# Register loads without bounds, and reads of results that wait for a computed number of slots

## The chip, the cores and the metric

The kernel runs on one core of a Trainium2 chip. The metric is the device time of one execution in microseconds (us). A core has a matrix engine (PE), a vector engine (DVE), a scalar engine (ACT), a general engine (POOL) and a queue engine (SP), each with an instruction stream of its own that is worked off in order. They wait for each other by semaphores. DMAs are issued by SP, ACT or POOL.

## The reference

`x` has 32 batches of 128 tokens with 128 features. A modulated attention gives `z`; then each token goes to the two of eight experts with the highest logits; the experts' results are weighed, added to `z`, normalised, and added to `x`.

```python
kx = modulated_linear(x, s, k_aff_w, k_aff_b, k_w, k_b).reshape(B, N, 16, 8)
A = softmax(einsum('bnhd,bnjd->bnhj', kx, kx) / sqrt(8))
z = modulated_linear(einsum('bnhj,bnjd->bnhd', A, kx).reshape(B, N, F), s, o_aff_w, ...)

topk_vals, topk_idx = jax.lax.top_k(z @ Wr.T + br, 2)
topk_w = softmax(topk_vals)
for e in range(8):
    cw = sum(topk_w * (topk_idx == e), axis=-1)
    out = out + cw[:, None] * (gelu(z @ W1[e].T + b1[e]) @ W2[e].T + b2[e])
return x + layernorm(out + z) * ln_w + ln_b
```

## The kernel before

The 32 batches are worked off as `C` = 8 chunks of `J` = 4 batches (512 tokens). For each chunk DVE makes the attention scores and sums (`scores`, `attend`), PE transposes and projects, and DVE picks two experts a token (`choose`) and ranks the tokens of each expert (`place`, from PE's counting matmuls of `ranks`, line 794 on). POOL then scatters each token's row to a DRAM buffer `xs` (`scatter`, line 317, eight indirect DMAs a chunk), in which each expert has a region of its own; 128 rows of a region are a tile.

The tiles are worked off in up to `K` = 71 slots. A tile gets a slot when it is full, the rest at the end; DVE writes after each chunk a list (`list_slots`) which tells of each slot its expert and its tile (`slot_tab`). Slot n is loaded by SP (`load_slot`, lines 230 to 246): it waits for the list and the scatter, loads the tile's number from `slot_tab` to a register, issues the DMA of 128 rows to `xg`, loads the expert's number to a register, and issues the DMA of that expert's first weights. The last chunk opens slots 49 to 70, 22 in number. PE transposes a slot's rows (`tokens_in`, with a register load of the expert on line 815), multiplies up (`up`, line 825) and down (`down`, line 839), ACT copies and applies the gelu, and POOL scatters the result rows to a second DRAM buffer `yd` (`results_out`, line 323), which signals one of `NY` = 4 semaphores `y_out[n % 4]` by 16 when it has landed. In PE's written order the slots' steps stand between the attention's steps, eight slots a chunk (`places`).

SP's order is: the first loads, all 71 `load_slot`, then `results_in` for the chunks 0 to 7 (512 KB each from `yd` to `av`), then `store`. `results_in(c)` waits until 63 slots have landed for chunks 0 to 6, and until all 71 have landed for chunk 7:

```python
last = K if c == C - 1 else TOP * J * (C - 1) + E - 1
for u in range(NY):
    sp.wait_ge(y_out[u], 16 * len(range(u, last, NY)))
```

DVE, after the last lists, adds a bias to the residual (`shift_residual`, line 663), and then `combine` takes the chunks in order (`total`, lines 672 to 679, then `inverse_deviations`, then `finish`, lines 698 and 701).

Of the kernel before, what the change touches and what calls it, by code (L numbers as in the profile page):

```python
# [17 lines left out]

def adaln_ffn(nc, x, xt, heads, small, w1s, w2t, norm, b2, out):  # L20

# [6 lines left out]
    f32, i32, u32, bf16 = mybir.dt.float32, mybir.dt.int32, mybir.dt.uint32, mybir.dt.bfloat16  # L30
    ALU, ACT, AX = mybir.AluOpType, mybir.ActivationFunctionType, mybir.AxisListType
# [3 lines left out]
    E, Q = w2t.shape[1], w2t.shape[2]  # L35
# [3 lines left out]
    J = 4  # L39
    C = B // J  # L40
# [11 lines left out]
    DEMOD_EPS, LN_EPS = 1e-8, 1e-12  # L52
    SCALE = 1.0 / math.sqrt(D)
    NOWHERE = 1.0

    def known(r):

# [25 lines left out]
    with ExitStack() as ctx:  # L83
        def sb(name, shape, dt=f32):
            return ctx.enter_context(nc.sbuf_tensor(name, shape, dt))
# [58 lines left out]
        found = sb("found", [128, 2])  # L144
        slotno = sb("slotno", [128, LISTS, 2])
        slot_tab = sb("slot_tab", [128, LISTS, 2], i32)
        W1B = FF + Q
        xg = sb("xg", [128, NX, W])
        yb = sb("yb", [128, NY, F])
# [13 lines left out]
        def up_weights(n):  # L163
# [3 lines left out]
            m = n if n < LATE else n - len(late)  # L167
            return w1b[:, m % NB], m - NB

        spare = kT[:, :, :].rearrange("p j n -> p (j n)")  # L170
        stats = spare[:, 0:6 * B].rearrange("p (b k) -> p b k", k=6)
        mv = spare[:, 6 * B:8 * B].rearrange("p (b k) -> p b k", k=2)
# [12 lines left out]
        def tiles(p):  # L185
# [5 lines left out]
                 "dif_ready", "prob_ready", "av_ready", "o_ps", "oT_ready", "z_ps", "zT_ready", "zt_ps", "z_ready",  # L191
                 "lg_ps", "gap_ready", "th_ready", "picked_ready", "rank_ps", "placed", "aimed", "weighed",
                 "slots_ready", "xg_ps", "xgT_ready", "h_ps", "h_ready", "y_ps", "y_ready",
                 "res_in", "x_shifted", "dev_ready", "scaled", "fin_ready", "out_done", "dve_chain"]
        s = {n: sem(n) for n in names}
        xT_in = [sem(f"xT_in{n}") for n in range(2)]
        scattered = [sem(f"scattered{c}") for c in range(C)]
# [7 lines left out]
        with nc.Block() as block:  # L205
            @block.sync
            def _(sp):
                def load(dst, src, done):
                    sp.dma_start(dst, src).then_inc(done, 16)  # L209

                load(head_sb[:, :], heads, s["heads_in"])
                load(small_sb[:, :], small, s["small_in"])
                load(norm_sb[:, :], norm, s["norm_in"])
                load(b2_sb[:, :], b2, s["b2_in"])
                load(x_in[:, 1], xt[:, J:2 * J], xT_in[1])

                sp.wait_ge(s["fill_set"], 1)
                rows = fill[:, :, :].rearrange("p r f -> p (r f)")
                whole = xs.rearrange("(p r) f -> p (r f)", p=128)
                for n in range(0, TILES * W, FILL * W):  # L220
                    m = min(FILL * W, TILES * W - n)
                    load(whole[:, n:n + m], rows[:, 0:m], s["filled"])
                load(w2T[:, :, :, :], w2t, s["w2_in"])
                load(xall[:, :, :], x, s["res_in"])
                sp.wait_ge(s["b2_split"], 1)
                load(b2d, b2s[:, :, :], s["b2_kept"])
                sp.wait_ge(s["b2_kept"], 16)
                load(b2p[0:P, :, :], b2d.rearrange("e a f -> a e f"), s["b2_placed"])

                def load_slot(n):  # L230

                    p, r = home(n)
                    sp.wait_ge(s["slots_ready"], r + 1)
                    sp.wait_ge(scattered[chunk_of(r)], 16 * TOP * J)
                    if n >= NX:
                        sp.wait_ge(y_out[(n - NX) % NY], 16 * ((n - NX) // NY + 1))
                    tile = sp.value_load(slot_tab[p:p + 1, r, 1:2], min_val=0, max_val=TILES - 1)  # L237
                    load(xg[:, n % NX], xs[bass.ds(tile * 128, 128), :], xg_in[n % NX])
                    expert = sp.value_load(slot_tab[p:p + 1, r, 0:1], min_val=0, max_val=E - 1)  # L239
                    weights, used = up_weights(n)  # L240
                    if used is None:
                        sp.wait_ge(s["s_ready"], C)
                        sp.wait_ge(s["av_ready"], C * J)
                    elif used >= 0:
                        sp.wait_ge(s["h_ready"], used + 1)
                    load(weights, w1s[bass.ds(expert * F, F), :], w1_in[n % NX])

                def results_in(c):

                    if c == 0:  # L250
                        sp.wait_ge(s["o_ps"], J * (C + 1))
                    last = K if c == C - 1 else TOP * J * (C - 1) + E - 1
                    for u in range(NY):
                        sp.wait_ge(y_out[u], 16 * len(range(u, last, NY)))
                    rows = yd[c * 128 * J * TOP:(c + 1) * 128 * J * TOP, :]
                    load(yg[:, c], rows.rearrange("(p j t) f -> p j t f", j=J, t=TOP), y_in[c])

                def store(c):
                    sp.wait_ge(s["fin_ready"], c + 1)
                    load(out[:, c * J:c * J + J], res[:, c], s["out_done"])  # L260

                for n in range(K):
                    load_slot(n)
                for c in range(C):
                    results_in(c)
                for c in range(C):
                    store(c)
                for u in range(NY):
                    sp.wait_ge(y_out[u], 16 * len(range(u, K, NY)))
                sp.wait_ge(s["out_done"], 16 * C)  # L270

            @block.gpsimd
            def _(pool):
# [12 lines left out]
                GP.iota(iota_e[:, :], [[1, E]], base=0, channel_multiplier=0, **exact)  # L286
                GP.iota(region[:, :], [[CAP * 128, E]], base=0, channel_multiplier=0, **exact)
                GP.iota(full[:, 0], [[CAP, E]], base=0, channel_multiplier=0)
                target = zrow[:, :, :, F].bitcast(i32).rearrange("p (c j) t -> p c j t", j=J)
                for c in range(C):  # L290
                    GP.iota(target[:, c], [[TOP, J], [1, TOP]], base=c * 128 * J * TOP, channel_multiplier=J * TOP)
# [209 lines left out]
            def _(dve):  # L501
# [137 lines left out]
                def list_slots(n):  # L639

                    u = n % 2
                    both = full[:, n:n + 2].rearrange("p a e -> p (a e)")
                    link(V.tensor_tensor(out=counted[:, :, :],
                                         in0=both.unsqueeze(1).broadcast_to([128, E, 2 * E]),
                                         in1=earlier[:, :, :, :].rearrange("p k a e -> p k (a e)"), op=ALU.mult))
                    link(V.tensor_reduce(out=first[:, n + 1], in_=counted[:, :, :], axis=AX.X, op=ALU.add))
                    V.tensor_tensor(out=tile_gap[:, 1 - u, 1:1 + E], in0=full[:, n], in1=first[:, n + 1],
                                    op=ALU.subtract)
                    link(V.tensor_tensor(out=tile_gap[:, u, 1 + E:1 + 2 * E], in0=full[:, n], in1=first[:, n + 1],
                                         op=ALU.subtract))  # L650
                    link(V.tensor_tensor(out=change[:, 1], in0=tile_gap[:, u, 1:1 + 2 * E],
                                         in1=tile_gap[:, u, 0:2 * E], op=ALU.subtract))
                    since = first[:, n:n + 2].rearrange("p a e -> p (a e)").unsqueeze(1).broadcast_to([128, 2, 2 * E])
                    link(V.scalar_tensor_tensor(out=chosen[:, :, :], in0=since, scalar=slotno[:, n, 1:2],
                                                in1=change[:, :, :], op0=ALU.is_le, op1=ALU.mult))
                    link(V.tensor_reduce(out=found[:, :], in_=chosen[:, :, :], axis=AX.X, op=ALU.add))
                    V.tensor_tensor(out=slot_tab[:, n], in0=found[:, :], in1=slotno[:, n], op=ALU.add
                                    ).then_inc(s["slots_ready"], 1)

                def shift_residual(c):  # L660
                    if c == 0:
                        dve.wait_ge(s["res_in"], 16)
                    V.tensor_tensor(out=xall[:, c * J:c * J + J], in0=xall[:, c * J:c * J + J],
                                    in1=lnb.unsqueeze(1).broadcast_to([128, J, F]), op=ALU.add
                                    ).then_inc(s["x_shifted"], 1)
# [66 lines left out]
                complete_last()  # L732
                list_slots(C - 1)
                list_slots(C)
                for c in range(C):
                    shift_residual(c)
                combine()
# [2 lines left out]
            def _(pe):  # L740
# [68 lines left out]
                def tokens_in(n):  # L809
                    p, c = home(n)  # L810
                    pe.wait_ge(xg_in[n % NX], 16 * (n // NX + 1))
                    if n:
                        pe.wait_ge(s["xgT_ready"], n)
                    transpose(pxg, xg[:, n % NX, 0:F]).then_inc(s["xg_ps"], 1)
                    expert_of[n] = pe.value_load(slot_tab[p:p + 1, c, 0:1], min_val=0, max_val=E - 1)

                def up(n):
                    u = n % 2
# [105 lines left out]
```

## Time and profile before

| | us |
|---|---|
| median of three runs | 380.67 (379.96 to 381.6) |
| the profiled execution | 381.71 |
| its span, first to last instruction | 380.0 |
| busy: PE / DVE / ACT / POOL | 263.6 / 272.3 / 221.4 / 171.3 |

DVE is busy over 90% of nearly every stretch up to two thirds of the span, then idle for some 65 us, and busy to the end. In the chain that ended last DVE has 34%, PE 24%, "issue" 12% and SP's queue 10%. Busy shares are averages over stages: the scores of the chunks (to about 258 us), the last slots (to about 340 us) and the combination are bound by different engines. In the rows below a wait shows as idle time in square brackets, with what ended it; "issue" is time in which an engine waited for nothing that the profile shows; SPq and PEldq are sequencers, whose instructions aren't counted as busy.

### The profile page before, as it was taken

How to read it: one execution, taken by the hardware profiler on the slowest of the kernel's cores; microseconds unless marked ns; L12 is line 12 of the kernel's file. 1: busy time of each engine (PE TensorE's matmuls, PEld its weight loads, DVE VectorE, ACT ScalarE, POOL GpSimd, SP SyncE). 2: the span in 40 equal slices, each digit the busy share in tenths (PEclk: the TensorE clock that was granted, in tenths of full speed). 3: DMA queues.
4: the chain of work that ended last, by engine and by line, in shares of the span. 5: the costliest groups of instructions: out<-in, count | busy, mean ns of one | idle time of the engine just before them, and what ended most of it. 6: DMA issues, size and time to landing. Idle time of an engine off the chain costs nothing.

```text
span 380.0 us, 7562 instructions
## 1 busy us (share of the span) xinstructions
PE 263.6 (69%) x2022; PEld 235.0 (62%) x2022; DVE 272.3 (72%) x499; ACT 221.4 (58%) x649; POOL 171.3 (45%) x168
## 2 busy tenths in 40 slices
PE   4125724755759988988997997799787999891000
PEld 2005604645648986976995997698677888791000
DVE  3679999999999989988998995942900000019996
ACT  3342351454468599588689756748563676670632
POOL 6000008308408736855874872786773444443000
PEclk9999955866958999999999998999998999996555
DMA  6999994101156176136527515623755666686016
GB/s 239 405 420 415 412 423 191 43 35 37 54 149 170 44 181 167 48 88 165 128 64 169 155 50 121 170 74 93 186 147 141 172 167 167 158 265 257 31 34 187
DMA packets 35219, 62.90 MB, mean 166 GB/s; under 512 B 5389, under 2 KB 18911, under 8 KB 34923
## 3 DMA queue, kind: packets, MB, share of 16 engines
q1 hardware_dynamic: 29851, 52.11, 45.4%
q0 software_dynamic: 4320, 8.47, 6.3%
q10 hardware_dynamic: 1008, 1.84, 1.4%
q8 instruction: 19, 0.31, 0.4%
q14 instruction: 21, 0.17, 0.2%
HBM read 34.33 MB, written 28.52 MB: 165 GB/s over the span
## 4 chain that ended last, share of the span: by engine, by line
DVE 34%; PE 24%; issue 12%; SPq 10%; ACT 10%; DMA 5%; POOL 3%; ACTq 0%; POOLq 0%
DVE av L574 8%; PE pH L825 6%; DVE prod L538 5%; PE pY L839 5%; SPq L209 5%; DVE SF L540 4%; PE pO L771 4%; PE pZ L771 4%; SPq L237 3%; SPq L239 3%; DMA xg<-xs 2%; ACT h L423 2%; DVE kT L676 2%; POOL xs L317 2%; DVE av L673 1%
## 5 line engine op out<-in xcount | busy, mean ns | idle before, releaser
L317 POOL DMA_INDIRECT xs<-zrow,row_x x64 | 78.9, 1233 | 96.6 <-DVE zrow L605 78.0
L323 POOL DMA_INDIRECT yd<-yb,xg x71 | 86.6, 1220 | 77.1 <-ACT yb L431 53.8
L839 PE MATMUL pY<-w2T,h 128*128 x568 | 76.9, 279 | 6.6 <-ACT yb L431 4.4
L423 ACT ACTIVATE h<-pH,w1b 128x128 f32<-128x128 f32 x224 | 64.6, 380 | 23.6 <-PE pH L825 23.6
L839 PEld LDWEIGHTS pY<-w2T,h 128*128 128x128 f32 x568 | 70.6, 195 | 9.1 <-issue 9.1
L574 DVE TENSOR_TENSOR av<-pair 128x2048 f32<-128x2048 f32 x32 | 71.2, 2287 | 0.3
L825 PE MATMUL pH<-xgT,w1b 128*128 128x128 f32 x448 | 65.7, 293 | 7.2 <-issue 3.7
L825 PEld LDWEIGHTS pH<-xgT,w1b 128*128 128x128 f32 x448 | 58.5, 204 | 13.5 <-issue 10.9
L672 DVE TENSOR_TENSOR av<-av 128x512 f32<-128x512 f32 x8 | 5.3, 668 | 64.8 <-DMA av<-yd 64.6
L771 PE MATMUL pO<-ident,av 128*128 128x128 f32 x256 | 35.8, 301 | 8.5 <-DVE av L574 8.5
L538 DVE TENSOR_TENSOR prod<-pX,pair 128x4608 f32<-128x4608 f32 x8 | 39.6, 4952 | 2.8 <-ACT pair L376 2.8
L540 DVE TENSOR_REDUCE SF<-prod 128x576 f32<-128x4608 f32 x8 | 39.6, 4954 | 0.3
L771 PEld LDWEIGHTS pO<-ident,av 128*128 128x128 f32 x256 | 32.9, 157 | 9.8 <-issue 6.5
L771 PE MATMUL pZ<-ident,av 128*128 128x128 f32 x256 | 32.4, 282 | 0.0
L431 ACT ACTIVATE yb<-pY,xg 128x128 f32<-128x128 f32 x71 | 27.7, 390 | 4.9 <-PE pY L841 4.9
L771 PEld LDWEIGHTS pZ<-ident,av 128*128 128x128 f32 x256 | 30.3, 148 | 0.1
L744 PE MATMUL pG<-ident,xg 128*128 128x128 f32 x71 | 20.7, 292 | 10.9 <-DMA xg<-xs 7.3
L395 ACT ACTIVATE oT<-pO,style 128x128 f32<-128x128 f32 x16 | 5.9, 368 | 30.2 <-PE pO L771 30.2
L415 ACT COPY xgT<-pG 128x128 f32<-128x128 f32 x71 | 19.6, 276 | 5.3 <-PE pG L744 5.2
L494 ACT ACTIVATE av<-av,kT 128x128 f32<-128x128 f32 x32 | 12.5, 480 | 16.4 <-DVE kT L692 16.4
L754 PE MATMUL pX<-xT,small_sb 128*128 128x512 f32 x16 | 13.2, 923 | 11.4 <-DVE SF L540 11.2
L744 PEld LDWEIGHTS pG<-ident,xg 128*128 128x128 f32 x71 | 10.1, 142 | 17.6 <-DMA xg<-xs 9.3
(135 smaller groups left out, 364.9 us busy)
## 6 DMA issues: line engine op xcount, KB each, us to landing
xs<-fill SPq DMA_DIRECT2D x21, 780.0 KB, 13.2
w1b<-in_w1s_dram SPq DMA_DIRECT2D x56, 258.0 KB, 2.9
xg<-xs SPq DMA_DIRECT2D x71, 65.0 KB, 2.4
av<-yd SPq DMA_DIRECT2D x8, 512.0 KB, 6.9
prod<-in_w1s_dram SPq DMA_DIRECT2D x8, 258.0 KB, 2.8
w2T<-in_w2t_dram SPq DMA_DIRECT2D x1, 2048.0 KB, 24.9
xall<-in_x_dram SPq DMA_DIRECT2D x1, 2048.0 KB, 28.9
out_dram<-av SPq DMA_DIRECT2D x8, 256.0 KB, 2.2
```

What stands on the lines that cost most here:

```text
L317: GP.indirect_dma_start(xs, index, zrow[:, c * J + j, t, :], None).then_inc(scattered[c], 16)
L323: GP.indirect_dma_start(yd, index, yb[:, n % NY, :], None, bounds_check=C * 128 * J * TOP - 1, oob_is_err=False).then_inc(y_out[n % NY], 16)
L415: A.copy(xgT[:, n % 2], pxg).then_inc(s["xgT_ready"], 1)
L423: last = A.activation(h[:, n % 2, q], pH[n % 2][:, 128 * q:128 * q + 128], ACT.Gelu, bias=weights[:, FF + q:FF + q + 1])
L431: A.activation(yb[:, n % NY], py, ACT.Copy, scale=xg[:, n % NX, F + 1:F + 2]).then_inc(s["y_ready"], 1)
L538: link(V.tensor_tensor(out=prod[:, :, :, :], in0=tiles(pX).unsqueeze(2).broadcast_to([128, J, R, F]), in1=window(c % 2, 0, J, R), op=ALU.m ...
L540: V.tensor_reduce(out=SF[:, :, 0, :, 0:R].rearrange("p j h s -> p j s h"), in_=prod[:, :, :, :].rearrange("p j r (h d) -> p j r h d", d=D) ...
L574: V.tensor_tensor(out=av[:, j].rearrange("p s (h d) -> p s h d", d=D), in0=p, in1=v, op=ALU.mult).then_inc(s["av_ready"], 1)
L744: return PE.transpose(dst, src, ident[0:n, 0:n])
L771: last = PE.matmul(tiles(pOZ[j % 2])[:, j], av[:, j, d], ident[:, :], start=d == 0, stop=d == H - 1, is_transpose=True)
L825: last = PE.matmul(pH[u][:, 128 * q:128 * q + 128], weights[:, 128 * q:128 * q + 128], xgT[:, u], start=True, stop=True)
L839: PE.matmul(py, h[:, u, q], w[:, bass.ds(expert * (Q * F) + q * F, F)], start=q == 0, stop=False)
```

## The change

The register loads of lines 237, 239 and 815 lose their bounds `min_val` and `max_val`. DVE gets a function `count_needed`, which works out for each chunk after how many slots its last row is computed, and from that the value that each of the four semaphores has to reach. SP loads 16 of these values to registers, with bounds, after the last slot, and the reads of chunks 0, 4, 6 and 7 wait for them; the reads of chunks 1, 2, 3 and 5 have no wait of their own. POOL writes one more constant (`turn_of`) at the start. The new buffers `holds`, `shift` and `slot_of` lie in `SF`, which is free by then.

```diff
-                    tile = sp.value_load(slot_tab[p:p + 1, r, 1:2], min_val=0, max_val=TILES - 1)
+                    tile = sp.value_load(slot_tab[p:p + 1, r, 1:2])
...
-                    expert = sp.value_load(slot_tab[p:p + 1, r, 0:1], min_val=0, max_val=E - 1)
+                    expert = sp.value_load(slot_tab[p:p + 1, r, 0:1])
...
-                    if c == 0:
-                        sp.wait_ge(s["o_ps"], J * (C + 1))
-                    last = K if c == C - 1 else TOP * J * (C - 1) + E - 1
                     for u in range(NY):
-                        sp.wait_ge(y_out[u], 16 * len(range(u, last, NY)))
+                        if c in until:
+                            sp.wait_ge(y_out[u], until[c][u])
...
                 for n in range(K):
                     load_slot(n)
+                sp.wait_ge(s["o_ps"], J * (C + 1))
+                sp.wait_ge(s["needs_ready"], 1)
+                until, done = {}, 0
+                for c in (C // 2 - 1, C - 3, C - 2, C - 1):
+                    until[done] = [sp.value_load(landed[0:1, c, u:u + 1], min_val=16,
+                                                 max_val=16 * len(range(u, K, NY))) for u in range(NY)]
+                    done = c + 1
...
+                def count_needed():
+
+                    link(V.tensor_scalar(out=last_row[:, :, :], in0=base[:, :, :], scalar1=127.0, scalar2=None,
+                                         op0=ALU.add))
+                    link(V.tensor_scalar(out=last_tile[:, :, :], in0=last_row[:, :, :], scalar1=7, scalar2=None,
+                                         op0=ALU.logical_shift_right))
+                    link(V.tensor_tensor(out=shift[:, :, :], in0=first[:, 1:LISTS + 1], in1=full[:, 0:LISTS],
+                                         op=ALU.subtract))
+                    every = [128, C, LISTS, E]
+                    link(V.tensor_tensor(out=holds[:, :, :, :],
+                                         in0=full[:, 1:LISTS + 1].unsqueeze(1).broadcast_to(every),
+                                         in1=last_tile[:, :, :].unsqueeze(2).broadcast_to(every), op=ALU.is_ge))
+                    link(V.scalar_tensor_tensor(out=holds[:, :, :, :], in0=holds[:, :, :, :], scalar=-FAR,
+                                                in1=shift[:, :, :].unsqueeze(1).broadcast_to(every),
+                                                op0=ALU.mult, op1=ALU.add))
+                    link(V.tensor_reduce(out=slot_of[:, :, :], in_=holds[:, :, :, :].rearrange("p c r e -> p c e r"),
+                                         axis=AX.X, op=ALU.min))
+                    link(V.tensor_tensor(out=slot_of[:, :, :], in0=slot_of[:, :, :], in1=last_tile[:, :, :],
+                                         op=ALU.add))
+                    link(V.tensor_reduce(out=needed[:, :], in_=slot_of[:, :, :], axis=AX.X, op=ALU.max))
+                    link(V.tensor_tensor(out=through[:, :, :], in0=needed[:, :].unsqueeze(2).broadcast_to([128, C, NY]),
+                                         in1=turn_of[:, :].unsqueeze(1).broadcast_to([128, C, NY]), op=ALU.add))
+                    link(V.tensor_scalar(out=rounds[:, :, :], in0=through[:, :, :], scalar1=2, scalar2=None,
+                                         op0=ALU.logical_shift_right))
+                    V.tensor_scalar(out=landed[:, :, :], in0=rounds[:, :, :], scalar1=16.0, scalar2=None, op0=ALU.mult
+                                    ).then_inc(s["needs_ready"], 1)
...
                 list_slots(C - 1)
                 list_slots(C)
+                count_needed()
                 for c in range(C):
                     shift_residual(c)
...
-                    expert_of[n] = pe.value_load(slot_tab[p:p + 1, c, 0:1], min_val=0, max_val=E - 1)
+                    expert_of[n] = pe.value_load(slot_tab[p:p + 1, c, 0:1])
```

## Rows read from the trace of the kernel before

**Rows 1.** The chain that ended last, 281 to 377 us: start us, us, what

```profile
281.89 2.36 DMA xs<-zrow,row_x
...
285.02 0.33 SPq L209
285.70 0.15 SPq L239
286.17 0.33 SPq L209
...
287.33 0.33 SPq L209
...
335.29 0.33 SPq L209
335.77 0.35 issue
336.11 4.03 DMA av<-yd
340.16 0.70 DVE av L672
...
361.52 0.59 DVE av L672
...
376.60 0.69 DVE av L701
```

**Rows 2.** Waits of SP's queue: engine line <- releaser: us in total, times, longest us

```profile
SPq L254 <- DMA yd<-yb,xg: 9.4, 1, 9.4
```

**Rows 3.** Register instructions by line: count, min/median/max ns, first and last start us

```profile
L237 SPq TENSOR_LOAD <-slot_tab x71: 262/268/470, 71.9 to 333.4; - x71
L237 SPq FUSED_REGOPS  x71: 152/152/178, 72.4 to 333.7; - x71
L237 SPq SEQ_ASSERT  x71: 18/18/37, 72.6 to 333.9; - x71
...
L209 SPq FUSED_REGOPS  x142: 46/46/51, 72.7 to 335.1; - x142
...
L815 PEldq FUSED_REGOPS  x71: 146/151/165, 76.7 to 337.3; - x71
```

**Rows 4.** Last slots: stretch; busy us (count) of PE, PEld, DVE, ACT, POOL; clock, DMA

```profile
284.30:336.00 51.70, 45.42 (x364) 42.05 (x364) 0.00 (x0) 31.62 (x121) 21.63 (x22) 0.97 0.63 162
```

**Rows 5.** Timeline of one round of the middle: start us, us, instruction [idle before <-releaser]

```profile
200.02 1.22 DVE L555 TENSOR_REDUCE mx<-SF 128x64 f32<-128x1024 f32 x1 [0.80 <-ACT SF L386]
...
201.07 1.13 PE L825 MATMUL pH<-xgT,w1b 128*128 128x128 f32 x8 [0.47 <-issue]
...
203.37 0.17 DVE L613 TENSOR_TENSOR base<-pR,base 128x8 f32<-128x8 f32 x1 [0.87 <-PE pR L804]
```

**Rows 6.** Timeline: SP's issues that open two chunks of slots, and DVE's following wait

```profile
229.64 0.33 SPq L209 DMA_DIRECT2D xg<-xs  x1
...
260.69 0.33 SPq L209 DMA_DIRECT2D xg<-xs  x1
...
265.64 0.17 DVE L613 TENSOR_TENSOR base<-pR,base 128x8 f32<-128x8 f32 x1 [3.44 <-PE pR L804]
```

**Rows 7.** POOL's issues beside DVE's work (timeline), and DVE's idle before the combination

```profile
242.48 8.90 DVE L574 TENSOR_TENSOR av<-pair 128x2048 f32<-128x2048 f32 x4
245.94 1.86 POOL L317 DMA_INDIRECT xs<-zrow,row_x  x1 [0.30 <-issue]
...
270.71 4.90 DVE L663 TENSOR_TENSOR xall<-xall,norm_sb 128x512 f32<-128x512 f32 x8
...
273.14 1.50 POOL L317 DMA_INDIRECT xs<-zrow,row_x  x1 [0.30 <-issue]
276.79 0.97 POOL L317 DMA_INDIRECT xs<-zrow,row_x  x1 [0.30 <-issue]
...
L672 DVE TENSOR_TENSOR av<-av 128x512 f32<-128x512 f32 x8 | 5.3, 668 | 64.8 <-DMA av<-yd 64.6
```

## What the change does to the time, worked out beforehand

> **What bounds the kernel now.** I read the chain of work that ended last first, from its end backwards. From 340.16 to the last instruction VectorE (DVE) combines the eight chunks without a pause, some 37 us of fixed work, so the span ends a fixed time after that start. What it starts on is the first read of results (`av<-yd`), issued at 336.11 and 4.03 us on its way. What holds that read back is SyncE's queue: from 285.02 to 335.62 the chain is SP itself, 44 loads of 22 slots, one after another [rows 1]. One slot takes 287.33 - 285.02 = 2.31 us, although SP waits for nothing in it. The reader is to see that SP is the bound by its own instructions, not by data.
>
> Next I asked what SP's queue waits for. On line 254, where the results are awaited, there is one wait of 9.4 us; it is the last one, for all 71 slots ahead of chunk 7's read [rows 2]. The other line 254 waits cost nothing: at 335.7 the 63 slots had long landed. Chunk 7 is wanted by DVE at 361.52 only [rows 1], so the 9.4 us are hidden as well. So reading "when a worked-out number has landed" removes two waits on which nothing hangs. With the reference's inputs I worked out the routing: the numbers are 59 for chunks 0 to 3, 60 for 4 and 5, 61 for 6 and 67 for 7 (one expert gets 119 of 8192 rows, and its only tile comes late).
>
> SP, last stretch: 22 slots x 2 loads x 0.25 = 11.0 us less, from 284.3 on. What is late next? PE is busy 45.4 of the 51.7 us of this stretch [rows 4], so the slots' end can't come forward by more than about 6 us; but the first read wants 59 slots, 12 fewer than all, and neither PE's end nor the last landing is on the path.
>
> SP and PE before that. In the middle of the kernel the chain goes round ACT, PE and DVE, and DVE has idle of 0.80 and 0.87 us in a round [rows 5]. A comparison counts only where PE restarts after waiting: at 201.07 the up matmul stands 0.47 us behind the transpose, for "issue", because the register load of line 815 lies between. PE's comparison is 151 ns [rows 3], so 0.25 us of the 0.47 go. The same stall stands on the chain in three rounds (this is one of three): 0.75 us. Elsewhere PE's sequencer runs ahead and the comparison is covered by queued matmuls; without that cover it would be 8 x 0.25 = 2 us a chunk. SP's load opens a chunk of slots on the chain twice, at 229.64 and 260.69 [rows 6]; the second reaches DVE through the rank matmuls, where it sits idle 3.44 us. Each gives 0.25. Sum of the middle: 1.25 us; bounds 0 and, if all of DVE's idle in four rounds went, about 1.25 + 4.
>
> **The part that costs: the new registers.** Between the last slot and the first read SP now makes 16 register loads, and these carry bounds. Each is 268 + 152 + 18 ns with three gaps of 0.04, 0.56 us: 16 x 0.56 = 9.0 us. The first read stands behind all of them, also behind those for chunks 4 to 7. Its four waits are against registers, a form that the trace doesn't show. From below they cost what waits on constants cost (nothing visible, 0.35 us "issue" ahead of the read stays [rows 1]); from above, each costs as much as a load, 4 x 0.56 = 2.2 us. I take 0.2, being nearest to a wait that is satisfied. The two other waits ahead of the loads (`o_ps`, `needs_ready`) have long been met.
>
> **DVE's count.** Eleven instructions stand behind the last slot list and before the residual shift, so they delay no list. Three have 576 elements a partition; from the 512-element shift (4.90 us for eight, 0.61 each) [rows 7] they are 0.69 each, and eight small ones about 0.2 each [rows 6]: 3.7 us, and the 64.6 us in which DVE waits for `av<-yd` hide them [rows 7] (without that cover it would be 3.7 on the path). But POOL is issuing the last chunk's scatters then, back to back, and SP's last stretch starts when these land [rows 1]. While DVE shifted the residual, two of POOL's steps took 1.50 instead of 0.97 us; while it did `av`, 1.86 [rows 7]. So 4.9 us of work with two SBUF inputs cost 1.1 us, 0.2 per us; beside `av` it is 0.9 in 2.2, 0.4 per us. The count has some 2 us of such work: 0.4 to 0.8, and from above two whole steps at 0.9, 1.8; from below nothing. I take 0.5. [...] The one added `iota` on POOL delays the fills of `xs` by its own length; the first to need them is the first chunk's scatter, far behind: nothing.
>
> **The sum.** -1.25 (middle) + 0.5 (scatters) - 11.0 (SP's 22 slots) + 9.0 (16 loads) + 0.2 (register waits) = -2.55. The profiled execution took 381.71 us with a span of 380.0, 1.04 above the median of the three runs; it would take 379.2, and the median 380.67 - 2.55 = 378.1.
>
> **Rivals.** (1) More from the middle. If the comparison lies on PE's path beyond the three stalls, the rounds shorten until DVE is the bound: 4 us more, 374.1. For it: DVE's idle is of just this kind. Against it: in between, PE is busy with no gap to win. 0.12. (2) Slower: the 152 ns are not comparison alone. The address operation behind it takes 46 ns; if 106 of the 152 ns are waiting for the loaded value, the next instruction will wait instead, and a load gives back 0.25 - 0.106 = 0.144. Then 44 x 0.144 = 6.3 us stand against 9.0 + 0.2 + 0.5, with 0.7 from the middle: +2.7, 383.4. It decides from a saving below 0.20 us a load on. Against it: PE's comparison takes the same 151 ns although it is another engine with a longer load. 0.12. (3) Register waits or new loads dearer than taken: with 4 x 0.56 for the waits the gain shrinks to 0.5, 380.1: no change. With scatters at 1.8 as well it is 381.4. 0.20. (4) The change doesn't do what it says: an unbounded load brings another check, so that SP's stretch stays; then + 9.0 + 0.2 + 0.5, 390. The diff shows nothing that would put it there. 0.03.
>
> **How the numbers follow.** Forecast 378.1 with 0.53, its own range 376.5 to 379.8 (middle 0 to 2, scatters 0 to 1, 16 loads half a microsecond either way). About 0.5%, 1.9 us, is what a measurement of this kernel can tell from no change, so faster means under 378.8. Of the forecast's 0.53 some 0.40 lie there and 0.13 within; with rival 1, faster 0.52; within: 0.13 + 0.18 of rival 3 = 0.31; slower: rivals 2 and 4 and a tail of 3, 0.17. The range for 8 in 10 runs from 374.5 to 382.0: it leaves out most of rivals 2 and 4 and the lower end of 1.
>
> **What would show it.** After the change the comparisons and assertions of lines 237, 239 and 815 are gone, and a slot of the last stretch takes 1.8 us on SP. SP is through with its slots some 12 us earlier, and then stands in 16 loads for 9 us; the first read goes out at about 333.5, and DVE begins at 337.6. No wait stands on results before chunk 7. If the address operation grows from 46 to 150 ns, rival 2 is right. If DVE's idle in a round falls by more than 0.6 us, rival 1. If POOL's steps after 272 are longer than 1.5 us for more than four of them, the scatters cost more than taken. I am wrong at the root if the first read doesn't leave directly behind the last of the 16 loads.

## The result: slower, and where the time came from

The changed kernel takes 392.85 us (median of four runs, 390.51 to 393.82) against 380.31 for the kernel before: a ratio of 1.032, 95% interval 1.026 to 1.038. I had forecast 378.1 and a range up to 382.0.

The page of after shows at once that something other than the forecast's path has become long. The first lines are the chain of waits by engine, the others two of the costliest groups (busy us, mean ns | idle before, releaser):

```profile
PE 50%; DVE 24%; ACT 12%; issue 9%; DMA 2%; POOL 2%; ACTq 0%; SPq 0%; POOLq 0%
...
L887 PE MATMUL pY<-w2T,h 128*128 x568 | 97.5, 299 | 10.5 <-ACT yb L451 6.0
L887 PEld LDWEIGHTS pY<-w2T,h 128*128 128x128 f32 x568 | 78.8, 193 | 25.7 <-issue 16.8
```

PE had 24% of the chain and has 50%; SP's queue had 10% and has none. The weight loads of the down matmuls, line 887 (839 before), have idle time of 25.7 us before them, 16.8 of it "issue"; in the page of before it was 9.1:

```profile
L839 PEld LDWEIGHTS pY<-w2T,h 128*128 128x128 f32 x568 | 70.6, 195 | 9.1 <-issue 9.1
```

The timeline of SP's issues in after (start us, us, instruction) says when the time was lost:

```profile
269.68 0.33 SPq L223 DMA_DIRECT2D xg<-xs  x1
...
296.48 0.33 SPq L223 DMA_DIRECT2D xg<-xs  x1
...
335.59 0.33 SPq L223 DMA_DIRECT2D w1b<-in_w1s_dram  x1
345.55 16.23 SPq L223 DMA_DIRECT2D av<-yd  x8
```

| event | before [rows 1, 6] | after | later by |
|---|---|---|---|
| SP opens the slots of chunk 7 (slot 41) | 260.69 | 269.68 | 9.0 |
| SP opens the last stretch (slot 49) | 285.02 | 296.48 | 11.5 |
| SP is through with its slots | 335.62 | 335.92 | 0.3 |
| the first read leaves | 336.11 | 345.55 | 9.4 |
| DVE's combination starts | 340.16 | 349.07 | 8.9 |
| span ends | 380.0 | 388.8 | 8.8 |

These are two single executions: before's (381.71 us) lies above all four of its timed runs, after's (390.51) is the fastest of its four. They are 8.8 us apart where the medians are 12.5 apart, and no trace shows where the other 3.7 lie.

So SP did give back 11.2 us in the last stretch and spent 9.4 of them on the 16 loads, both nearly as forecast. The loss is the first 11.5 us, in the middle of the kernel, where I had expected a gain of 1.25. The register instructions of after show the cause (count, min/median/max ns):

```profile
L863 PEldq TENSOR_LOAD <-slot_tab x71: 297/304/487, 76.2 to 360.5; - x71
...
L887 PEldq FUSED_REGOPS  x568: 37/108/186, 87.2 to 368.7; - x190
...
L887 PEldq SEQ_ASSERT  x284: 18/18/24, 87.5 to 368.6; - x142
...
L889 PEldq FUSED_REGOPS  x142: 37/105/173, 89.1 to 369.1; - x142
L889 PEldq SEQ_ASSERT  x71: 18/18/18, 89.3 to 369.0; - x71
```

The load of line 863 (815 before) is alone now: its comparison and assertion are gone. But line 887 has 284 assertions, four a slot, and line 889, the bias, has 71, one a slot; both have twice as many register operations as in before. There the same lines (839 and 841) had one operation for each address, no assertion, and the comparison and assertion stood at the load:

```profile
L815 PEldq FUSED_REGOPS  x71: 146/151/165, 76.7 to 337.3; - x71
L815 PEldq SEQ_ASSERT  x71: 18/18/24, 76.9 to 337.5; - x71
```

```profile
L839 PEldq FUSED_REGOPS  x284: 46/46/51, 87.1 to 342.6; - x142
```

```profile
L841 PEldq FUSED_REGOPS  x71: 46/46/46, 87.6 to 342.8; - x71
```

```profile
L887 PEldq FUSED_REGOPS  x8: 37/105/173, 301.9 to 303.5; - x8
L887 PEldq SEQ_ASSERT  x4: 18/18/18, 302.1 to 303.4; - x4
```

```profile
L889 PEldq FUSED_REGOPS  x2: 37/105/173, 303.6 to 303.9; - x2
L889 PEldq SEQ_ASSERT  x1: 18/18/18, 303.8 to 303.8; - x1
```

```profile
L839 PEldq FUSED_REGOPS  x4: 46/46/46, 305.2 to 305.6; - x4
```

```profile
L841 PEldq FUSED_REGOPS  x1: 46/46/46, 305.7 to 305.7; - x1
```

At the bias of that slot stand one operation of 37 ns and one of 173; of all 142 of line 889, too, half are 37 and half 173, since the median, 105, is the mean of the least and the greatest. Each address costs 173 ns of comparison, 18 of assertion and 37 of address operation in after, and 46 ns in before. From the first assertion to the fifth are 303.8 - 302.1 = 1.7 us in after, from the first address operation to the fifth 305.7 - 305.2 = 0.5 in before: with gaps 0.42 us a use against 0.12, so 0.30 more. Of the DMA addresses that SP forms from its undeclared registers none is compared: line 223 has one operation for each of 142 addresses, and no assertion:

```profile
L223 SPq FUSED_REGOPS  x142: 46/46/55, 72.4 to 335.4; - x142
```

### The profile page after: what moved, and what is told of

It reads as the page before. It is cut to its first block, busy times and chain, and to the rows that moved or that the text cites. A ratio compares the mean times of both kernels' runs of the same rounds, so it can differ in the third digit from the quotient of the medians.

```text
span 388.8 us, 7899 instructions
## 1 busy us (share of the span) xinstructions
PE 294.2 (76%) x2022; PEld 247.1 (64%) x2022; DVE 277.6 (71%) x510; ACT 224.9 (58%) x649; POOL 171.0 (44%) x169
## 4 chain that ended last, share of the span: by engine, by line
PE 50%; DVE 24%; ACT 12%; issue 9%; DMA 2%; POOL 2%; ACTq 0%; SPq 0%; POOLq 0%
PE pY L887 18%; PE pH L873 14%; DVE av L594 7%; DVE prod L558 5%; PE pZ L819 5%; PE pO L819 4%; DVE SF L560 4%; ACT av L514 3%; PE pG L792 2%; PE pY L889 2%; ACT L443 2%; ACT pair L410 1%; ACT L410 1%; ACT h L443 1%; DVE SF L576 1%
## 5 line engine op out<-in xcount | busy, mean ns | idle before, releaser
L343 POOL DMA_INDIRECT yd<-yb,xg x71 | 85.7, 1207 | 103.3 <-ACT yb L451 79.0
L887 PE MATMUL pY<-w2T,h 128*128 x568 | 97.5, 299 | 10.5 <-ACT yb L451 6.0
L887 PEld LDWEIGHTS pY<-w2T,h 128*128 128x128 f32 x568 | 78.8, 193 | 25.7 <-issue 16.8
L873 PEld LDWEIGHTS pH<-xgT,w1b 128*128 128x128 f32 x448 | 57.6, 201 | 12.8 <-issue 12.8
L451 ACT ACTIVATE yb<-pY,xg 128x128 f32<-128x128 f32 x71 | 26.7, 376 | 26.1 <-PE pY L889 26.1
L802 PE MATMUL pX<-xT,small_sb 128*128 128x512 f32 x16 | 12.7, 889 | 11.4 <-DVE SF L560 11.2
L435 ACT COPY xgT<-pG 128x128 f32<-128x128 f32 x71 | 18.8, 264 | 0.1
L889 PE MATMUL pY<-b2p,ones_b 128*128 x71 | 16.2, 229 | 0.3
L374 ACT ACTIVATE zT<-pZ,small_sb,demod 128x128 f32<-128x128 f32 x32 | 12.0, 456 | 6.0 <-PE pZ L827 6.0
```

What stands on the lines that cost most here:

```text
L343: GP.indirect_dma_start(yd, index, yb[:, n % NY, :], None, bounds_check=C * 128 * J * TOP - 1, oob_is_err=False).then_inc(y_out[n % NY], 16)
L451: A.activation(yb[:, n % NY], py, ACT.Copy, scale=xg[:, n % NX, F + 1:F + 2]).then_inc(s["y_ready"], 1)
L873: last = PE.matmul(pH[u][:, 128 * q:128 * q + 128], weights[:, 128 * q:128 * q + 128], xgT[:, u], start=True, stop=True)
L887: PE.matmul(py, h[:, u, q], w[:, bass.ds(expert * (Q * F) + q * F, F)], start=q == 0, stop=False)
L889: PE.matmul(py, ones_b[:, :], bias[:, bass.ds(expert * F, F)], start=False, stop=True).then_inc(s["y_ps"], 1)
```

## Experiments

Two theories were to be told apart first: A, the loss is these comparisons on PE; B, it comes from the computed reads (DVE's count, the registers, the waits). Three parts of the change can be made one by one: SP's loads without bounds, PE's load without bounds, the computed reads.

**PE alone** (`e2_pe_alone`):

```diff
# the kernel before
-                    expert_of[n] = pe.value_load(slot_tab[p:p + 1, c, 0:1], min_val=0, max_val=E - 1)
+                    expert_of[n] = pe.value_load(slot_tab[p:p + 1, c, 0:1])
```

> The kernel before with the bounds of PE's register load taken away and nothing else. Theory A: the middle gets about 11.8 us longer, as in after, and the last 22 slots go at PE's 2.95 us a slot instead of SP's 2.31; the 63rd slot lands about 349 and DVE's combination begins at about 352 instead of 340: 392 us (390 to 395). Theory B: no change or a little faster, 379 to 381 us.

Measured in a single run: 396.41 us, against 380.97 for before on the same chip. SP opens the last stretch at 296.10, practically as in after. One line, and the smallest of the three parts by its purpose, makes the whole loss and more. It is 1.4 us above my band: the first read leaves at 350.55, and the combination begins at 353.95 instead of the 352 I had worked out.

**All but PE** (`e1_pe_bounds_back`):

```diff
# the changed kernel
-                    expert_of[n] = pe.value_load(slot_tab[p:p + 1, c, 0:1])
+                    expert_of[n] = pe.value_load(slot_tab[p:p + 1, c, 0:1], min_val=0, max_val=E - 1)
```

> The changed kernel, with the bounds of PE's register load (line 815 of before) put back; SP's loads stay without bounds and the reads stay behind the 16 registers. Theory A: the loss is PE's. A register without bounds is compared at each place where it addresses a matmul operand, five times a slot (about 0.30 us of sequencer time more each), instead of once at the load. Then this kernel gives the forecast without PE's share: against before -0.5 (SP opens two chunks of slots) -11.2 (22 slots on SP) +9.5 (the 16 loads, as the trace of after has them) +0.1 = -2.1, 378.2 us. Theory B: the loss comes from the computed reads (DVE's count, the registers, the waits against them), and PE is slow because its data come late. Then this kernel stays slow, 390 us or more.

Measured: 377.11 us, 0.990 of before (0.986 to 0.993). The comparison is back at the load, and the lines of the uses have none, only 284 and 71 address operations of 46 ns (lines 863, 887 and 889):

```profile
L863 PEldq SEQ_ASSERT  x71: 18/18/28, 76.2 to 331.0; - x71
```

```profile
L887 PEldq FUSED_REGOPS  x284: 46/46/51, 87.2 to 336.2; - x142
```

```profile
L889 PEldq FUSED_REGOPS  x71: 46/46/46, 87.7 to 336.3; - x71
```

Theory B is out; with PE's bounds back the kernel lands 1.0 us from the forecast of 378.1. That it lands so near is in part luck: it is 3.9 us below before on its own chip, where the sum without PE's share has 1.8. In its trace the last stretch opens at 281.63 (285.02 in before), takes 41.1 us (50.6), so 9.5 less and not 11.0, and the first read leaves 9.75 us behind SP's last slot.

**SP alone** (`e3_sp_alone`) and **the computed reads alone** (`e4_reads_alone`):

```diff
# e3: the kernel before
-                    tile = sp.value_load(slot_tab[p:p + 1, r, 1:2], min_val=0, max_val=TILES - 1)
+                    tile = sp.value_load(slot_tab[p:p + 1, r, 1:2])
...
-                    expert = sp.value_load(slot_tab[p:p + 1, r, 0:1], min_val=0, max_val=E - 1)
+                    expert = sp.value_load(slot_tab[p:p + 1, r, 0:1])
# e4: the changed kernel with the bounds of all three slot loads put back
```

> The kernel before with the bounds of SP's two register loads a slot taken away and nothing else; the reads wait for 63 and 71 landed slots as before. Theory A (SP's queue is the bound of the last stretch, and PE's pace of 2.0 us a slot lies just behind it): -0.5 for the two openings and -11.2 for 22 slots; the first read leaves at about 324.5, and the 63rd slot has landed at about the same time: 369 us (368 to 371). A rival: without SP's bound the slots' own pace (PE, landing of results) ends last and the read waits for the 63rd slot: 372 to 374 us, with a wait of 3 us or more on line 254 for the first read.

> The kernel before with the computed reads alone (DVE's count, 16 register loads with bounds, reads waiting against registers); the slot loads of SP and PE keep their bounds. Theory A: the 16 loads stand on the path in full, DVE's count and the waits cost nothing: 380.3 + 9.5 = 389.8 us. Theory B: the same 9.5 and on top the count's share in the scatters, up to 1.8 us: 391 us or more. If instead the reads leave early because fewer slots are wanted: under 380 us.

Measured: e3 371.43 us, 0.976 of before (0.973 to 0.979); e4 387.94 in a single run, 7.0 above before on the same chip. So on the kernel before the computed reads cost rather than gain, and the part that gains is SP's alone. In e3 theory A was 2.4 us too hopeful: SP's waits for results, and the first read behind SP's last slot load, show the rival at work in part (waits: us in total, times, longest; then the timeline):

```profile
SPq L254 <- DMA yd<-yb,xg: 14.4, 2, 11.8
```

```profile
322.70 0.33 SPq L209 DMA_DIRECT2D w1b<-in_w1s_dram  x1
325.84 15.58 SPq L209 DMA_DIRECT2D av<-yd  x8
```

SP is through at 323.03 and waits 14.4 - 11.8 = 2.6 us for the 63rd slot. In these runs that wait comes up where PE paces the slots and SP is ahead of it: by the same two columns it is 2.9 us in e2, 4.9 in e8 and 7.5 in e9 (both below), while before, after and e5 have none for their first read. In e4, where SP is slower (through at 333.78), there is no wait (the 63rd slot's scatter began at 325.60), and the loads stand in the path bare:

```profile
333.45 0.33 SPq L223 DMA_DIRECT2D w1b<-in_w1s_dram  x1
343.11 1.78 SPq L223 DMA_DIRECT2D av<-yd  x4
```

From 333.78 to 343.11 are 9.3 us. That e4's time rose by 7.0 and not 9.5 fits a difference in the middle: up to the last lists e4 has the order of before, yet it opens slot 41 at 258.90 where the profiled execution of before does at 260.69. That execution has a pause of some 2 us (DVE's wait for the ranks at 236.47 was 3.30 us; in e1, e3 and e4 it is 0.89 to 1.09). Differences to it in the middle are therefore some 2 us too favourable to the others; against e4, which opens the last stretch at 282.70, after's loss there is 296.48 - 282.70 = 13.8 us rather than 11.5. Whether the other executions of before have the pause too isn't shown; e4's single run doesn't settle it.

**No comparison on PE at all** (`e5_pe_known`). The range is declared here without a check at run time:

```diff
# e3_sp_alone
-                    expert_of[n] = pe.value_load(slot_tab[p:p + 1, c, 0:1], min_val=0, max_val=E - 1)
+                    expert_of[n] = nc.s_assert_within(pe.value_load(slot_tab[p:p + 1, c, 0:1]), 0, E - 1,
+                                                      skip_runtime_bounds_check_because="...")
```

> SP's slot loads without bounds as in e3_sp_alone, reads waiting on the constants 63 and 71; PE's register is declared to lie within its bounds with no comparison at run time, neither at the load nor at the five uses. Theory A (PE's loss lay in the comparisons at the uses; the one at the load costs 0.25 us where PE restarts after a wait): against e3_sp_alone 0.75 us less in the middle, and 0.1 to 0.25 us a slot less in the last stretch, where the 63rd slot ends last there: 2 to 4 us, 368.5 us (367.5 to 370). If the comparison at the load is covered throughout, the same as e3_sp_alone, 371.4.

Measured: the load of line 815 has no comparison and no assertion, and each address (lines 840 and 842) is one operation of 46 ns:

```profile
L840 PEldq FUSED_REGOPS  x284: 46/46/46, 87.3 to 331.6; - x142
```

```profile
L842 PEldq FUSED_REGOPS  x71: 46/46/46, 87.8 to 331.7; - x71
```

The time is 367.82 us, 0.964 of before (0.960 to 0.969), the fastest kernel of this study, 3.6 us below e3 (which ran on another chip; before's medians there are 381.64 and 380.97). Slot 41 opens at 256.31 instead of e3's 258.11: the middle gains 1.8 us, more than the 0.75 I had worked out, since DVE's wait for the mirrored scores shrinks too (0.51 instead of 0.81 us in the round at 199). The first read leaves right behind SP's last load, at 320.86; the 63rd slot is there. The bounds are no guard any more: the declaration rests on the list that DVE writes.

**How many comparisons** (`e8_one_use_unbounded`, `e9_three_uses_unbounded`):

```diff
# e5_pe_known; "loose" is the same register, undeclared
-                    PE.matmul(py, ones_b[:, :], bias[:, bass.ds(expert * F, F)], start=False, stop=True
+                    PE.matmul(py, ones_b[:, :], bias[:, bass.ds(loose * F, F)], start=False, stop=True
# e9 besides, for q = 0 and 1 of four
-                        PE.matmul(py, h[:, u, q], w[:, bass.ds(expert * (Q * F) + q * F, F)], ...)
+                        PE.matmul(py, h[:, u, q], w[:, bass.ds(loose * (Q * F) + q * F, F)], ...)
```

> e5_pe_known with the unbounded register at one of the five uses (the bias matmul), so one comparison a slot at a use. PE's sequencer needed 2.88 us a slot with five comparisons, one after another, in after's trace; each is 0.30 us. With one it needs about 1.7 us a slot, less than the 2.0 us of the matmuls themselves: Theory A expects no change beyond 1 us against e5_pe_known. If each comparison stands on the path by itself, whatever their number: 22 x 0.3 us in the last stretch and some 2 us in the middle, 6 us or more slower.

> The same with three of the five uses unbounded. PE's sequencer then needs 2.88 - 2 x 0.30 = 2.28 us a slot, more than the matmuls' 2.0. Theory A (a step: free until the sequencer needs longer than the matmuls, then 0.3 us a slot for each further comparison): 0.3 us a slot in the last stretch, 14 slots of it up to the 63rd, 4 us, and 1 to 2 us in the middle: 5 to 6 us slower than e5_pe_known. If each comparison costs by itself: 18 us or more slower.

Measured: e8 372.16 us, 0.976 of before (0.969 to 0.982), 4.3 above e5; e9 380.87, 0.999 of before (0.995 to 1.002), 13.1 above e5. Both readings missed: one comparison isn't free, and three cost 13, between the 6 and 18 that were offered. The assertions of the 71 slots are 71 in e8 (line 844) and 142 + 71 in e9 (lines 842 and 844). The pace of the slots is to be read from the same 20 us (300 to 320) of each kernel; the first number after the length is PE's busy time, with the count of its matmuls, of which a slot has 18. In the order e5, e3, e8, e9, after:

```profile
300.00:320.00 20.00, 20.00 (x181) 19.73 (x181) 0.00 (x0) 15.43 (x61) 9.70 (x11) 1.00 0.72 195
```

```profile
300.00:320.00 20.00, 19.40 (x170) 18.49 (x169) 0.00 (x0) 14.16 (x55) 9.11 (x10) 1.00 0.74 193
```

```profile
300.00:320.00 20.00, 19.48 (x169) 18.57 (x168) 0.00 (x0) 14.32 (x56) 8.84 (x9) 1.00 0.80 208
```

```profile
300.00:320.00 20.00, 18.53 (x149) 16.96 (x147) 0.00 (x0) 12.51 (x48) 7.87 (x8) 1.00 0.73 199
```

```profile
300.00:320.00 20.00, 18.60 (x123) 15.19 (x123) 0.00 (x0) 11.63 (x42) 6.27 (x7) 1.00 0.80 204
```

| kernel | comparisons a slot on PE | us a slot, 18 x 20 / count |
|---|---|---|
| e5 | none | 1.99 |
| e3 | one, at the load | 2.12 |
| e8 | one, at a use | 2.13 |
| e9 | three, at uses | 2.42 |
| after | five, at uses | 2.93 |

The granted clock is 1.00, full speed, in all five. Where the one comparison stands made no difference here (2.12 us a slot at the load, 2.13 at a use). The first costs 0.14 us a slot, the next two 0.15 each, the last two 0.25 each. With none, PE is busy all the time (20.00 us of 20); with five, the last down matmuls of a slot start at the pace of their address operations: in the slots from 296 to 340 the fourth weight's stand 0.39 to 0.48 us behind the third's, and the bias's 0.42 to 0.56 behind the fourth's. Five uses of 0.42 us are 2.1 of the 2.93 us. My step ("free until the sequencer needs longer than the matmuls") was too sharp. The small cost of one comparison is an average: from one slot's transpose to the next, e3 and e8 take by turns 1.96 to 2.08 and 2.24 to 2.40 us, where e5 takes 1.96 to 2.12. So nearly a whole comparison is paid at every second slot and next to nothing at the others; why they alternate isn't shown.

**The computed reads once more**, on kernels without comparisons on PE: four loads for the first read alone (`e6_first_read_computed`), and the whole change (`e10_after_pe_known`).

```diff
# e6: the changed kernel with PE's range declared as in e5, and
-                for c in (C // 2 - 1, C - 3, C - 2, C - 1):
+                for c in (C // 2 - 1,):
...
                         if c in until:
                             sp.wait_ge(y_out[u], until[c][u])
+                        elif c >= C // 2:
+                            last = K if c == C - 1 else TOP * J * (C - 1) + E - 1
+                            sp.wait_ge(y_out[u], 16 * len(range(u, last, NY)))
# e10: the changed kernel with PE's range declared as in e5, all 16 loads kept
```

> e5_pe_known with DVE's count and the computed wait for the first four chunks' reads alone: four register loads with bounds instead of 16; chunks 4 to 6 wait for 63 slots, chunk 7 for 71. In e3_sp_alone the first read waited 2.6 us for the 63rd slot after SP had nothing left to do; 59 slots have landed by then. Four loads cost 4 x 0.55 = 2.2 us. Theory A: 0.4 us gained or nothing against e5_pe_known (within 1 us of it). If the number to wait for were what matters: 2 us or more faster than e5_pe_known.

> The changed kernel whole, but PE's register is declared to lie within its bounds, so that no comparison is made on PE at run time, neither at the load nor at the uses. Theory A: what is left of the change against e5_pe_known is the computed reads alone. Their 16 loads with bounds (0.55 us and more each, 9.4 us in the trace of after) stand between SP's last slot and the first read; the read leaves at about 330.3 instead of 320.9, and no wait on results stands ahead of it: 367.8 + 9.4 = 377 us, less about 1 us for reads that no longer meet the slots' loads: 376 us (375 to 377.5). If the computed numbers were worth something: under 372 us.

Measured: e6 369.89 us, 0.970 of before (0.963 to 0.976), 2.1 above e5 with overlapping intervals; e10 374.79, 0.983 (0.977 to 0.989), 7.0 above e5. For e6 I had expected to be within 1 us of e5: I took e3's wait of 2.6 us for the 63rd slot as there to be saved, and e5 has no such wait, so e6's four loads stand bare (322.57 to 325.10 in its trace). Here, where SP's own instructions end last, the computed number was worth nothing, and its four registers cost about the 2.5 us that they took (2.1 by the medians). In e10 the read stands behind the 16 loads (318.87 to 328.32 are 9.4 us):

```profile
318.54 0.33 SPq L223 DMA_DIRECT2D w1b<-in_w1s_dram  x1
328.32 3.80 SPq L223 DMA_DIRECT2D av<-yd  x8
```

e10 came out 1.2 us better than expected, just outside the range; SP was through with its slots 1.8 us earlier than in e5. In e5's last stretch two of SP's DMA issues take 0.92 and 1.99 us (at 291.91 and 313.49) where most take 0.33; e10's longest take 0.54 and 0.61. Why an issue takes longer isn't shown.

Where PE is slow it is otherwise. In e2 and in after PE works off the slots at nearly the same times, but e2's first read waits for the 63rd slot and leaves 5 us later than after's (345.55), which waits for a computed number, 59 by my routing. After's 63rd slot is scattered only when its first read has gone (e2's read, then POOL in after):

```profile
350.55 22.36 SPq L209 DMA_DIRECT2D av<-yd  x8
```

```profile
346.90 0.98 POOL L343 DMA_INDIRECT yd<-yb,xg  x1 [1.92 <-ACT yb L451]
```

In e2 the read leaves 3.9 us after that slot's scatter (346.64); with constants the changed kernel's first read would by that have left at about 350.8, an estimate. So there the computed numbers let it go sooner, 16 loads and all. How much of this reaches the end isn't shown: after's median is 3.6 us below e2's single run, but SP's loads differ too, and the changed kernel with constants was not run.

## Why the prediction was wrong

**The step that failed** is PE's, in "SP and PE before that". I wrote that of the 0.47 us "0.25 go" because PE's comparison is 151 ns, and took what becomes of the loaded register for granted. The rows of before showed one comparison a slot and, on the line of the matmuls, one address operation at each of its four uses; I costed the place where the bounds stand and didn't go to the places where the register is used: their cost stood at nothing in the sum, without a reason. The 0.25 us themselves did go; in the same place of a round in after the up matmul stands 0.22 us behind the transpose, no longer 0.47:

```profile
208.30 1.13 PE L873 MATMUL pH<-xgT,w1b 128*128 128x128 f32 x8 [0.22 <-issue]
```

**SP's last stretch** held: -11.0 by the sum; from 285.02 to 335.62 were 50.6 us, from 296.48 to 335.92 are 39.4, so -11.2. In e1, e3 and e5 it is less, the stretch takes 41.0 to 41.3, and one DMA issue of SP in it 1.60 to 1.99 us instead of 0.33; in e8 and e10 it takes 39.3. Rival 2 (the comparison only waits for the loaded value) is out: the address operation stayed at 46 ns.

**The 16 loads** held: 9.0 by the sum; 335.97 to 345.37 are 9.4. Line 280 in after:

```profile
L280 SPq TENSOR_LOAD <-landed x16: 261/268/439, 336.0 to 344.9; - x16
L280 SPq FUSED_REGOPS  x16: 147/147/169, 336.3 to 345.2; - x16
```

**The register waits** held: the first read leaves 0.18 us behind the last assertion, waits included, against 0.49 us behind SP's last slot in before and, with constants, 0.19 us in e5; so four of them cost no more here than waits on constants. Rival 3 falls with that. As forecast, results are waited for only once in after, ahead of chunk 7's read:

```profile
SPq L266 <- DMA yd<-yb,xg: 12.5, 1, 12.5
```

**DVE's count** was mis-sized and it didn't matter: 3.7 by the sum, 4.9 measured. The reduction over a turned view took 1.20 us where I had 0.69 for it, and the rest of the 1.2 us is spread over the others:

```profile
282.61 0.19 DVE L682 TENSOR_SCALAR last_row<-base 128x64 int32<-128x64 f32 x1
...
285.23 1.20 DVE L695 TENSOR_REDUCE SF<-SF 128x64 f32<-128x576 f32 x1
...
287.51 4.95 DVE L710 TENSOR_TENSOR xall<-xall,norm_sb 128x512 f32<-128x512 f32 x8
```

**The scatters** cost nothing, where I took 0.5. From the first to the last of the last chunk's scatters (timeline of after) are 293.70 - 279.78 = 13.92 us, as in before to a hundredth (267.97 to 281.89):

```profile
279.78 0.96 POOL L337 DMA_INDIRECT xs<-zrow,row_x  x1 [0.30 <-issue]
...
284.88 1.15 POOL L337 DMA_INDIRECT xs<-zrow,row_x  x1 [0.30 <-issue]
...
287.63 1.40 POOL L337 DMA_INDIRECT xs<-zrow,row_x  x1 [0.30 <-issue]
289.34 1.50 POOL L337 DMA_INDIRECT xs<-zrow,row_x  x1 [0.30 <-issue]
...
293.70 0.95 POOL L337 DMA_INDIRECT xs<-zrow,row_x  x1 [0.30 <-issue]
```

One step that began beside the count's two-input work (283.6 to 285.2) took 1.15 instead of 0.96 us, another (at 283.61) stayed at 0.96; beside the residual shift, which the count had moved back, two took 1.40 and 1.50, where before had 1.50 [rows 7] and, for a scatter of results, 1.54. The stretched steps moved; they did not become more in sum. The same distance is 13.5 us in e1, e4 and e10, which have the count, and 13.4 and 13.9 in e5 and e3, which don't.

**PE's comparison on its own**, the gain that I had in mind, exists: e5, with the range declared, has it (1.99 us a slot against 2.12 in e3, the middle 1.8 us shorter); after and e2, with the range left out, don't.

**The end of the span** has little room left in after even without the 16 loads: ACT scales the results only after its last slot, from 369.80 to 382.21, and DVE takes the last of them at 384.68. The two ends are 2.5 us apart, so with PE at its new pace an earlier first read would have brought at most about that much (an estimate from these two times).

## What to carry to other kernels

In this kernel the bounds on PE's register didn't only cost a comparison at the load (0.13 us a slot, e3 against e5), they also saved one at each of five uses as an address (0.94 us a slot, after against e5): before taking them off, count the uses, and look on each engine's own sequencer for what replaces them. The shared edit ("no bounds") was right on SP's queue (e3, 0.976 of before) and wrong on PE's (e2, 396.41 us against 380.97); make it queue by queue. And before computing what a wait should be for, see whether that wait ever ends last: in the kernel before, and in the fastest one here, it didn't, and the registers cost 9.4 us; where PE set the pace of the slots, the wait did end last (2.6 us in e3, 2.9 in e2, 7.5 in e9), and there the read of after, which waited for a computed number, left at 345.55 against 350.55 in e2.

## What the hardware showed that I hadn't expected

PE with its matmuls at the full granted clock was held at 2.93 us a slot by its sequencer, with five comparisons of 0.42 us each, address included, against 1.99 us without. The cover that queued matmuls give to sequencer work wasn't all or nothing here: 0.14 us a slot for the first comparison, paid at every second slot, and 0.25 for each of the last two, although the comparison at a use takes the same 173 ns in e8, e9 and after. And on SP the waits against registers were as cheap as those against constants (the read leaves 0.18 us behind the last assertion in after, 0.19 behind the last slot in e5); the load of that register is what cost, 0.59 us on average with its comparison (16 in 9.4 us).
